# Norms of layers 0 to 2 in portions of two batches, splits moved, attention 2 begun in the MLP

## The diff under test

The steps `n1`, `n2`, `n3`, `n4` are divided: statistics become steps `m1` to `m4` over two batches each, `n` keeps the power on GpSimd, `n3`'s centring becomes `g3`, and `y1` to `y4` take two batches. In attention 2 these steps lie between further attention steps. The mask moves ahead within `FIRST`, as does the first split of the MLP's weights (`w` 4), and the other three (`w` 5 to 7) move into it from attention 1; the splits of layer 2's weights (`w` 2, 3) move to steps 9 and 10 of attention 1; `k1`, `v0` and `v1` of the second half change places; `k2` and `v2` of the second half move from the MLP into attention 1; the first splits of layer 3 (`W3`) move to attention 2's steps 8 to 14. Three score steps and two exponentials of attention 2 move into the MLP's second half. `COPIED_ON_DVE` says which copies of turned probabilities VectorE makes: 3 instead of 8 in layer 1, 10 instead of 16 in layer 2. The waits follow the new steps. In `JOIN_2`, `JOIN_3` and `last_mlp`, `n4` and `y4` are replaced by `norm4` and `scaled4` at the same places.

```diff
@@ -95,20 +95,32 @@
     return [(name, h, 0), (name, h, 1)]
 
 
+def norm4(a, half):
+
+    return [("m4", a, (half, 0)), ("m4", a, (half, 1)), ("n4", a, half)]
+
+
+def scaled4(a, half):
+
+    return [("y4", a, (half, 0)), ("y4", a, (half, 1))]
+
+
 FIRST = (two("c", 0) + [("M", 0, 0)] + two("x", 0) + two("q0", 0) + [("wo", 0, 0), ("w", 0, 0), ("cols", 0, 0), ("s0", 0, 0), ("V", 0, 0)]
-         + two("k1", 0) + [("w", 0, 1)] + two("v0", 0) + [("p0", 0, 0)] + two("v1", 0) + two("c", 1) + two("pv0", 0)
-         + two("x", 1) + [("n1", 0, 0)] + two("q0", 1) + [("y1", 0, 0), ("s0", 1, 0)] + two("z1", 0) + two("k1", 1) + two("q1", 0)
-         + [("bias", 0, 0), ("mask", 0, 0), ("w", 0, 4)])
+         + two("k1", 0) + [("w", 0, 1)] + two("v0", 0) + [("p0", 0, 0), ("mask", 0, 0)] + two("v1", 0) + two("c", 1) + two("pv0", 0) + two("m1", 0)
+         + [("n1", 0, 0)] + two("x", 1) + [("w", 0, 4)] + two("v0", 1) + two("y1", 0) + two("q0", 1) + [("w", 0, 5)] + two("z1", 0)
+         + [("s0", 1, 0), ("q1", 0, 0), ("w", 0, 6), ("v1", 1, 0), ("q1", 0, 1), ("w", 0, 7)])
 
 ATTEND1 = attention_order(1, {
-    0: two("v0", 1), 1: [("p0", 1, 0), ("v1", 1, 0)], 2: two("pv0", 1), 3: [("v1", 1, 1), ("n1", 1, 0), ("w", 0, 2)],
-    4: [("y1", 1, 0), ("w", 0, 3), ("w", 0, 5)], 5: two("z1", 1), 6: two("q1", 1), 7: [("bias", 1, 0)], 8: [("w", 0, 6)], 11: [("w", 0, 7)],
-    13: two("ctx1", 0), 14: [("o1", 0, 0)], 15: [("o1", 0, 1)], 16: [("n2", 0, 0), ("k2", 0, 0)], 17: [("y2", 0, 0), ("k2", 0, 1)],
-    18: [("v2", 0, 0), ("bias", 0, 1)], 19: two("z2", 0), 20: [("cols", 0, 1)]})
-
-MLP_A = mlp_order(0, {0: two("ctx1", 1), 1: [("o1", 1, 0)], 2: [("o1", 1, 1), ("n2", 1, 0)], 3: [("y2", 1, 0), ("cols", 0, 2), ("bias", 1, 1)],
-                      4: [("k2", 1, 0)], 5: [("k2", 1, 1)], 6: [("v2", 1, 0)], 7: two("z2", 1)})
-MLP_B = mlp_order(1, {1: two("x2", 0), 2: [("bias", 0, 2)], 3: [("q2", 0, 0)], 4: [("q2", 0, 1)]})
+    0: [("k1", 1, 0)], 1: [("p0", 1, 0), ("k1", 1, 1)], 2: [("pv0", 1, 0), ("m1", 1, 0)], 3: [("pv0", 1, 1), ("m1", 1, 1), ("n1", 1, 0)],
+    4: [("v1", 1, 1)], 5: two("y1", 1), 6: two("z1", 1), 7: two("q1", 1), 8: [("bias", 0, 0)], 9: [("w", 0, 2)], 10: [("w", 0, 3), ("bias", 1, 0)],
+    11: [("cols", 0, 1), ("cols", 0, 2)], 13: two("ctx1", 0), 14: [("o1", 0, 0), ("m2", 0, 0)], 15: [("o1", 0, 1), ("m2", 0, 1), ("n2", 0, 0)],
+    16: [("k2", 0, 0)], 17: two("y2", 0) + [("k2", 0, 1)], 18: two("z2", 0) + [("v2", 0, 0), ("bias", 0, 1)], 19: [("k2", 1, 0), ("k2", 1, 1)],
+    20: [("v2", 1, 0)]})
+
+MLP_A = mlp_order(0, {0: two("ctx1", 1), 1: [("o1", 1, 0), ("m2", 1, 0)], 2: [("o1", 1, 1), ("m2", 1, 1), ("n2", 1, 0)],
+                      4: two("y2", 1) + [("bias", 1, 1)], 7: two("z2", 1)})
+EARLY_A = {7: [("S", 2, 0)], 8: [("S", 2, 1), ("X", 2, 0)], 9: [("S", 2, 2), ("X", 2, 1)]}
+MLP_B = mlp_order(1, {1: two("x2", 0), 2: [("bias", 0, 2)], 3: [("q2", 0, 0)], 4: [("q2", 0, 1)], **EARLY_A})
 HEADS_ATT = H3 // HG3
 PASSES = 2 * HEADS_ATT
 
@@ -153,29 +165,30 @@
     return order
 
 
-ATTEND2 = attention_order(2, {2: two("x2", 1), 4: [("q2", 1, 0)], 5: [("q2", 1, 1), ("bias", 1, 2)],
-                              21: two("ctx2", 0), 22: [("o2", 0, 0)], 23: [("o2", 0, 1)], 24: [("n3", 0, 0), ("W3", 0, 1)], 25: [("y3", 0, 0)],
-                              26: [("n4", 0, 0), ("W3", 0, 2)], 27: [("y4", 0, 0), ("W3", 0, 0)], 28: [("h3", 0, (0, 0)), ("h3", 0, (0, 1))],
-                              29: [("bias3", 0, 0), ("row3", 0, 0)], 32: [("k3", 0, (0, 0))], 33: [("k3", 0, (1, 0))], 34: [("v3", 0, 0)],
-                              35: [("q3", 0, (0, 0))], 36: [("v3", 0, 1)]})
-JOIN_1 = (two("ctx2", 1) + [("q3", 0, (1, 0)), ("o2", 1, 0), ("o2", 1, 1), ("S3", 0, (0, 0)), ("n3", 1, 0), ("S3", 0, (1, 0)), ("P3", 0, (0, 0)),
-          ("k3", 0, (0, 1)), ("T3", 0, (0, 0)), ("P3", 0, (1, 0)), ("y3", 1, 0), ("k3", 0, (1, 1)), ("PV3", 0, (0, 0)), ("n4", 0, 1), ("W3", 1, 1),
-          ("S3", 0, (0, 1)), ("T3", 0, (1, 0)), ("P3", 0, (0, 1)), ("v3", 0, 2), ("PV3", 0, (1, 0)), ("S3", 0, (1, 1)), ("T3", 0, (0, 1)), ("y4", 0, 1),
+ATTEND2 = [step for step in attention_order(2, {
+    3: two("x2", 1), 5: [("q2", 1, 0)], 6: [("q2", 1, 1), ("bias", 1, 2)], 8: [("W3", 0, 1)], 11: [("W3", 0, 2)], 14: [("W3", 0, 0)], 17: [("row3", 0, 0)],
+    21: two("ctx2", 0), 22: [("o2", 0, 0)], 23: [("o2", 0, 1), ("m3", 0, 0)], 24: [("m3", 0, 1), ("n3", 0, 0)], 25: [("g3", 0, 0)], 26: [("g3", 0, 1)],
+    27: [("y3", 0, 0)], 28: [("y3", 0, 1)], 29: [("m4", 0, (0, 0))], 30: [("m4", 0, (0, 1)), ("n4", 0, 0)], 31: [("y4", 0, (0, 0))],
+    32: [("y4", 0, (0, 1)), ("k3", 0, (0, 0))], 33: [("h3", 0, (0, 0)), ("h3", 0, (0, 1)), ("k3", 0, (1, 0))], 34: [("bias3", 0, 0), ("v3", 0, 0)],
+    35: [("q3", 0, (0, 0))], 36: [("v3", 0, 1)]}) if step not in sum(EARLY_A.values(), [])]
+JOIN_1 = (two("ctx2", 1) + [("q3", 0, (1, 0)), ("o2", 1, 0), ("o2", 1, 1), ("S3", 0, (0, 0)), *two("m3", 1), ("n3", 1, 0), *two("g3", 1), ("S3", 0, (1, 0)), ("P3", 0, (0, 0)),
+          ("k3", 0, (0, 1)), ("T3", 0, (0, 0)), ("P3", 0, (1, 0)), *two("y3", 1), ("k3", 0, (1, 1)), ("PV3", 0, (0, 0)), *norm4(0, 1), ("W3", 1, 1),
+          ("S3", 0, (0, 1)), ("T3", 0, (1, 0)), ("P3", 0, (0, 1)), ("v3", 0, 2), ("PV3", 0, (1, 0)), ("S3", 0, (1, 1)), ("T3", 0, (0, 1)), *scaled4(0, 1),
           ("P3", 0, (1, 1)), ("v3", 0, 3), ("W3", 1, 2), ("PV3", 0, (0, 1)), ("h3", 0, (1, 0)), ("k3", 1, (0, 0)), ("h3", 0, (1, 1)), ("bias3", 0, 1),
           ("T3", 0, (1, 1)), ("k3", 1, (1, 0)), ("q3", 0, (0, 1)), ("PV3", 0, (1, 1)), ("q3", 0, (1, 1)), ("WO3", 0, 0)])
...
...
+COPIED_ON_DVE = {1: (7, 9, 11), 2: range(1, 21, 2)}
...
@@ -252,7 +266,7 @@
 T_FILLS, O_FILLS = [], []
 for step in ORDER:
     if step[0] == "T":
-        T_FILLS += [(("T", step[1], 2 * step[2] + e), "V" if e and step[2] % 2 else "A") for e in range(2)]
+        T_FILLS += [(("T", step[1], 2 * step[2] + e), "V" if e and step[2] in COPIED_ON_DVE[step[1]] else "A") for e in range(2)]
     elif step[0] == "T3":
         T_FILLS.append((step, "A"))
     elif step[0] in T_READERS:
@@ -517,7 +531,8 @@
                 eng.wait_ge(S["T_full"], n + 1)
                 if t < TURNED:
                     if layer == 1:
-                        eng.wait_ge(S["pv0_done"], 2 * HALVES)
+                        if t >= 2:
+                            eng.wait_ge(S["pv0_done"], 2 * (t - 1))
                     else:
                         eng.wait_ge(S["g_used"], HALVES * MT)
                 else:
...
@@ -907,13 +922,12 @@
                     nc.vector.tensor_tensor(dst, bank[:, :, :, 0:d], inv[:, :, :, None].broadcast_to([P, nb, nh, d]),
                                             ALU.mult).then_inc(S["A_dve"], 1)
 
-                def moments(half):
-
-                    at = half * NB
-                    for b in range(at, at + NB):
+                def moments(first):
+
+                    for b in range(first, first + 2):
                         nc.vector.bn_stats(stats[:, b], x_all[:, b]).then_inc(S["vstep"], 1)
-                    step_done(NB)
-                    for b in range(at, at + NB):
+                    step_done(2)
+                    for b in range(first, first + 2):
                         nc.vector.bn_aggr(mv[:, b], stats[:, b]).then_inc(S["var_ready"], 1)
 
                 for step in ORDER:
@@ -1029,33 +1043,32 @@
                             last = nc.vector.scalar_tensor_tensor(out=x_all[:, h * NB + b], in0=Ob[n % 2][:, e * D:(e + 1) * D],
                                                                   scalar=r0[:, h, b:b + 1], in1=x_all[:, h * NB + b], op0=ALU.mult, op1=ALU.add)
                         last.then_inc(S["O_dve"], 1)
-                    elif what in ("n1", "n2"):
-                        if what == "n1":
-                            dve.wait_ge(S["O_dve"], read_by(O_FILLS, O_AT[("pv0", h, 1)] + 1, "V"))
+                    elif what in ("m1", "m2", "m3"):
+                        if what == "m1":
+                            dve.wait_ge(S["O_dve"], read_by(O_FILLS, O_AT[("pv0", h, i)] + 1, "V"))
                         else:
-                            dve.wait_ge(S["A_dve"], read_by(A_FILLS, A_AT[("o1", h, 1)] + 1, "V"))
-                        moments(h)
-                    elif what in ("y1", "y2"):
-                        dve.wait_ge(S["rstd_ready"], count(NORMS, ("n" + what[1], h, 0)))
-                        for b in range(NB):
-                            at = h * NB + b
-                            nc.vector.tensor_scalar(oz[h][:, b], x_all[:, at], mv[:, at, 0:1], rstd[:, at:at + 1], ALU.subtract, ALU.mult
+                            dve.wait_ge(S["A_dve"], read_by(A_FILLS, A_AT[("o1" if what == "m2" else "o2", h, i)] + 1, "V"))
+                        moments(h * NB + 2 * i)
+                    elif what in ("y1", "y2", "y4"):
+                        half, j = i if what == "y4" else (h, i)
```

(47 more changed lines are left out.)

## The program it belongs to

```python
x = x + alpha * (softmax(x Wq^T (ctx Wk^T)^T / 16) ctx Wv^T) Wo^T              # layer 0, one head
h = x + attention(layer_norm(x), ctx, 16 heads of 16) @ cproj_w + cproj_b      # layer 1
x = h + gelu_tanh(layer_norm(h) @ fc_w + fc_b) @ proj_w + proj_b               # its MLP, 256 -> 1024 -> 256
x = layer_norm(x + attention(x, ctx, 32 heads of 8, 8 of keys) @ Wo + bo) * gamma + beta   # layer 2
x = x + attention(layer_norm(x), ctx, 16 heads of 128, bias_k, bias_v) @ wo1 + bo1         # layer 3
x = x + attention(layer_norm(x), ctx, 16 heads of 128, bias_k, bias_v) @ wo2 + bo2
return x + gelu(layer_norm(x) @ w_fc1 + b_fc1) @ w_fc2 + b_fc2
```

## Baseline

| what | value |
| --- | --- |
| median of 3 runs | 951.33 us (951.15 to 952.51) |
| the profiled execution's own time | 950.92 us |
| its span in the trace | 949.1 us |
| mean granted TensorE clock | 0.959 |
| TensorE busy | 876.6 us, 92% of the span |
| VectorE busy | 588.5 us, 62% |
| ScalarE busy | 444.4 us, 47% |
| GpSimd busy | 306.4 us, 32% |

### One profiled run, no edit

How to read it: one execution, slowest core, us unless ns; L and a number is a source line. 1 busy time by engine, 2 the same in 40 slices (tenths; PEclk the granted TensorE clock), 3 DMA queues, 4 the chain that set the end, 5 groups by cost and what they waited for, 6 DMA issues and landing times.

```text
span 949.1 us, 18224 instructions
## 1 busy us (share of the span) xinstructions
PE 876.6 (92%) x6223; PEld 740.6 (78%) x6223; DVE 588.5 (62%) x1935; ACT 444.4 (47%) x1128; POOL 306.4 (32%) x376
## 2 busy tenths in 40 slices
PE   7898899998998897999999999978999999998798
PEld 5765677874555476899999999877998989997697
DVE  3566756645777748566566656765665666565564
ACT  3254642325774533555545554434555454545321
POOL 8144831106664604222222222313232233122210
PEclk9997988998999898999999999989999999999799
DMA  9300000001000100111111101401101101110001
GB/s 274 103 2 1 2 1 1 2 19 38 2 2 1 35 2 22 35 56 41 37 37 57 55 26 35 145 12 46 36 26 52 57 23 35 56 23 1 1 1 45
DMA packets 33577, 34.19 MB, mean 36 GB/s; under 512 B 3286, under 2 KB 32640, under 8 KB 33488
## 3 DMA queue, kind: packets, MB, share of 16 engines
q1 hardware_dynamic: 32144, 31.60, 11.0%
q0 software_dynamic: 1344, 1.44, 0.7%
HBM read 31.97 MB, written 1.05 MB: 35 GB/s over the span
## 4 chain that ended last, share of the span: by engine, by line
PE 66%; DVE 9%; issue 3%; POOL 2%; ACT 2%; DVEq 0%; ACTq 0%; POOLq 0%
PE bank L283 13%; PE bank L284 13%; PE bank L285 13%; PE bank L1425 5%; PE bank L1406 5%; PE bank L1322 3%; PE bank L1412 3%; PE bank L1332 2%; DVE E L888 2%; PE bank L1346 1%; DVE stats L914 1%; PE bank L1352 1%; PE bank L1454 1%; PE bank L1456 1%; PE bank L1455 1%
## 5 line engine op out<-in xcount | busy, mean ns | idle before, releaser
L717 POOL TENSOR_TENSOR E<-E,rs 128x256 f32<-128x256 f32 x128 | 78.7, 615 | 353.0 <-DVE rs L1146 353.0
L825 ACT ACTIVATE E<-bank,nm 128x129 f32<-128x129 f32 x256 | 91.9, 365 | 88.9 <-DVE nm L1140 88.0
L669 POOL TENSOR_TENSOR E<-E,nm 128x512 f32<-128x512 f32 x96 | 97.7, 1040 | 89.1 <-DVE nm L888 89.0
L726 ACT ACTIVATE PT<-bank 128x256 f32<-128x256 f32 (+1 forms) x130 | 50.3, 387 | 124.4 <-PE bank L1412 122.7
L888 DVE CUSTOM_DVE_ANT_0 E<-bank,mask 128x128 f32<-128x128 f32 x384 | 84.8, 286 | 25.0 <-PE bank L1322 25.0
L1146 DVE RECIPROCAL rs<-sum 128x2 f32<-128x2 f32 x128 | 21.2, 166 | 110.0 <-ACT E L825 109.9
L1425 PE MATMUL bank<-PT,v 128*128 128x128 f32 x512 | 80.3, 280 | 4.0 <-DVE v L1132 1.9
L1425 PEld LDWEIGHTS bank<-PT,v 128*128 128x128 f32 x512 | 73.5, 195 | 11.3 <-ACT PT L726 4.4
L789 ACT ACTIVATE E<-E 128x512 f32<-128x512 f32 x96 | 59.2, 629 | 46.8 <-POOL E L669 46.8
L1406 PE MATMUL bank<-kT,qT 128*128 128x129 f32 x512 | 78.9, 277 | 1.6 <-ACT qT L816 1.6
L283 PE MATMUL bank<-w_v,cT 128*128 128x256 f32 x256 | 77.3, 302 | 0.8 <-DVE kT L1122 0.5
(11 more groups left out here) (276 smaller groups left out, 2377.3 us busy)
## 6 DMA issues: line engine op xcount, KB each, us to landing
wst_q<-in_L_xattn_wq_dram SPq DMA_DIRECT2D x16, 256.0 KB, 2.8
wst_k<-in_L_xattn_wk_dram SPq DMA_DIRECT2D x16, 256.0 KB, 3.4
wst_v<-in_L_xattn_wv_dram SPq DMA_DIRECT2D x16, 256.0 KB, 3.6
wo_st<-in_L_xattn_wo_dram SPq DMA_DIRECT2D x16, 256.0 KB, 3.8
v_row<-in_L_xattn_bv_dram SPq DMA_DIRECT2D x16, 128.0 KB, 3.5
bias_v_row<-in_L_xattn_bias_v_dram SPq DMA_DIRECT2D x16, 128.0 KB, 4.2
oz<-in_ctx_dram SPq DMA_DIRECT2D x2, 512.0 KB, 8.9
x_all<-in_x_dram SPq DMA_DIRECT2D x2, 512.0 KB, 12.3
```

The lines of the kernel that those rows point to most:

```text
L669: nc.gpsimd.tensor_tensor(E[:, t % SLOTS], E[:, t % SLOTS], nm[:, t % SLOTS, :, None].broadcast_to([P, 4, P]), ALU.subtract).then_inc(S["s ...
L717: nc.gpsimd.tensor_tensor(e, e, rs3[:, G % EXPS, 0:nb, None].broadcast_to([P, nb, P]), ALU.mult).then_inc(N["P_ready"], 1)
L825: last = nc.scalar.activation(E3[:, G % EXPS, b, :], Sb[G % 2][:, b * T3:(b + 1) * T3], ACT.Exp, scale=SCALE3, bias=nm3[:, G % EXPS, b:b + ...
```

## Forecast, written ahead of the run

TensorE, busy 92% of the span, was taken to bound the kernel. Two thirds of the 26.5 us lost above five steady stretches, 17 us, taken from 951.3 us gave 934 us, range 919 to 947 us.

## On the chip

The edit saved 2.5% of the run time.

The changed kernel takes 928.18 us (median; 927.27 to 931.12) against 951.24 us before: 0.9752 of the time, 95% interval 0.9734 to 0.977, 23.1 us less. The profiled execution took 927.27 us, its span is 925.5 us and the mean granted clock 0.976 (before: 949.1 us, 0.959). TensorE does the same 6223 products, but is busy for 862.7 us and not 876.6 us, since more of them run at the full clock; its idle time falls from 72.5 to 62.8 us.

What follows compares the result with a forecast made beforehand.

Steps and rivals of the forecast that it cites:

- Five stretches: 72-96, 120-144, 216-240, 288-312 and 312-336 us, said to lose 9.0, 5.3, 4.1, 6.6 and 7.7 us, together 32.7 us.
- the steady rate: Middle of attention 2, 264 to 288 us: busy time times granted clock delivers 22.75 us, losing 1.25 us.
- two thirds of that: Estimated share of the 26.5 us lost in layers 0 to 2 that the change wins: 17 us.
- the base: Loss at norm steps, attention starts and the MLP hand-over, above five steady stretches: 26.5 us.
- A wait is paid for twice: In layers 0 to 2 the granted clock falls to 0.72 after waits; this loss is included in the 32.7 us.
- The portions don't all fit into VectorE's gaps: Norm portions between attention steps: VectorE is already busy 18.31 of 24 us in the steady stretch, so not all fit.
- The dependent chain of norms 3 and 4 keeps its length: Norm 3 and norm 4: their dependent chain stays as long; a reason for taking only two thirds of 26.5 us.
- nothing is taken for the second half's norms behind attention 2: Second half's norms behind attention 2 stay nearly as they are; no gain counted.
- The way to a slower kernel: Portions stretch free attention steps; two steady stretches lose 2 x 5.35 us more, giving 962 us; slower by over 0.2%: 0.08.

## Afterwards

### Why the prediction was right, and where it was not

The forecast was 934 us, faster by 17 us; measured are 928.2 us, 23.1 us less. The direction held, for the reason given: TensorE's work is the same 6223 products, and what shrank is the time in layers 0 to 2 in which it waits or runs at a lower clock. Over the span its idle time fell by 9.7 us and its busy time by 13.9 us.

The main cause is VectorE's program order. Before, the pieces of a norm stood together between two attention steps, so that the softening of the next scores came late and the whole pipeline behind it stood still. In the second half of attention 2 the old kernel held VectorE with one step from 298.4 to 305.2 us: statistics, centring and a weight split stood ahead of the softening, which began at 302.90 us, and TensorE's next scores waited for it (start us, us, engine, line, operation, count; the kernel before, VectorE and then TensorE):

```profile
298.86 1.40 DVE L914 BATCH_NORM_STATS2 stats<-x_all 128x6 f32<-128x256 f32 x4
300.29 0.38 DVE L917 BATCH_NORM_AGGREGATE mv<-stats 128x2 f32<-128x6 f32 x4
300.70 1.67 DVE L1052 SCALAR_TENSOR_TENSOR oz<-x_all,mv,rows 128x256 f32<-128x256 f32 x4
302.29 0.69 DVE L1115 TENSOR_TENSOR w_k<-wst_k,w_k 128x512 fp32r<-128x512 f32 x1
302.90 0.28 DVE L888 CUSTOM_DVE_ANT_0 E<-bank,mask 128x128 f32<-128x128 f32 x1
```

```profile
300.33 0.63 PE L1346 MATMUL bank<-PT,v 128*9 128x128 f32 x16
304.72 2.08 PE L1322 MATMUL bank<-k2mB,qT 32*128 32x512 f32 x4 [3.77 <-DVE nm L888]
```

With the steps spread, the longest such wait in this half is 0.9 us, and the stretch from its first to its last score falls from 66.3 to 54.3 us. With only norms 3 and 4 of the first half and three weight splits put together again it takes 64.4 us. With the norm steps spread, but the two portions of each side by side, it takes 56.7 us, so that the halves are the smaller part of it. Part of the 12.0 us is work moved and not saved: norm 4's scaling and transposition now stand behind the last score, and from there to the last output product the changed kernel takes 25.0 us and not 21.0 us. Attention 1 falls from 68.0 to 59.6 us; with the old order of the start, attention 1 and the first half's MLP put back it takes 64.4 us, with VectorE's copies put back 61.9 us.

By the kernel's time, putting that old order back alone cost 8.4 us, putting norms 3 and 4 of the first half together again 4.9 us, leaving out the early start of attention 2 2.4 us and giving VectorE its copies back 1.7 us. Each is uncertain by nearly 3 us, which covers the last two. They add up to 17.4 us of the 23.6 us that the ratio of 0.9752 gives; the rest is within the uncertainty of such a sum.

Point by point:

- *Five stretches lose 26.5 us above the steady rate, and two thirds of that, 17 us, can be won.* The two thirds were the mis-sized term: 23.1 us came, 0.87 of the base. By place the base held where norms were spread: attention 1 was counted with 7.8 us and gained 8.4 us, attention 2 with 14.6 us and gained 14.2 us (from the MLP's last product to attention 2's last output product). The hand-over to the MLP, counted with 4.1 us, gave 0.6 us together with the MLP: keys and values of layer 2 moved into it, and its clock is still 0.86. That the total comes near the base is in part luck: 2.9 us were won ahead of attention 1, where nothing was counted, and 2.5 us were lost behind attention 2.
- *A wait is paid for twice, since the clock falls after it.* This step was mostly not borne out at the one wait where it was tried. With TensorE kept busy by idle transposes through a 3.75 us wait, the scores behind it ran at the full clock (1.13 us, not 2.08 us). That saved TensorE 4.4 us over two steps, but 2.8 us of it went into waiting for VectorE sooner, and the other 1.6 us were lost again when the clock fell after the next waits: the stretch took 64.8 us against 64.4 us. Busy time times granted clock counts loss well, but VectorE set most of the pace. That TensorE's busy time fell by 13.9 us at equal work is a sign of the gain; it does not make the clock its cause.
- *The portions don't all fit into VectorE's gaps.* They don't: VectorE is busy 21.46 of 24 us from 288 to 312 us in the changed kernel, and the waits are 22 short ones instead of 18. Yet the clock stays at 1.00, and the 9.5 us of the 26.5 us that were held back for this were too much: 3.4 us stayed out.
- *The dependent chain of norms 3 and 4 keeps its length, and nothing is taken for the second half's norms behind attention 2.* Nothing came from there: 4.0 us of the spread norms' gain go back between the last score and the last output product, where most of norm 4 now stands, and from there to the end the changed kernel takes 2.5 us longer than before. The kernels with a part taken back take 1.4 to 2.7 us longer there as well; no run shows why.
- *The way to a slower kernel, steady stretches slowed by the portions,* did not come: the steady stretch from 240 to 264 us still has TensorE busy for 22.57 us at a clock of 1.00.

### What to carry to other kernels

When one list orders all engines, look for the engine whose queue holds a long block of side work ahead of the step that the critical engine waits for, and lay its pieces between several steps; the total work of that engine need not fall (VectorE was busy for 588.5 us before and is busy for 588.8 us after). Do not count a low clock behind a wait as a second loss before asking whether TensorE at full speed would only wait sooner for the same engine: here 2.8 of 4.4 us went that way. Do not count a stretch that became shorter without looking at what was moved behind it: with most of norm 4 behind the last score, 4.0 us of the 12.0 us came back there.

### What was not expected of the hardware

VectorE's pieces take longer beside GpSimd's work. The norm's centring of four batches took 1.67 us in one block before, and in two spread blocks 2.28 and 1.54 us after, both while GpSimd subtracts (start us, us, engine, line, operation, shapes, count; the kernel before, then the changed one with VectorE's lines and GpSimd's):

```profile
300.70 1.67 DVE L1052 SCALAR_TENSOR_TENSOR oz<-x_all,mv,rows 128x256 f32<-128x256 f32 x4
```

```profile
283.31 2.28 DVE L1065 SCALAR_TENSOR_TENSOR oz<-x_all,mv,rows 128x256 f32<-128x256 f32 x2
...
287.69 1.54 DVE L1065 SCALAR_TENSOR_TENSOR oz<-x_all,mv,rows 128x256 f32<-128x256 f32 x2
```

```profile
283.09 2.22 POOL L684 TENSOR_TENSOR E<-E,nm 128x512 f32<-128x512 f32 x2
286.51 2.04 POOL L684 TENSOR_TENSOR E<-E,nm 128x512 f32<-128x512 f32 x2 [1.20 <-DVE nm L903]
```

Spreading alone does not do it: with the steps spread and the two portions side by side, the four centrings took 1.66 us again, at a place where GpSimd had nothing to do from 288.88 to 292.54 us:

```profile
289.96 1.66 DVE L1065 SCALAR_TENSOR_TENSOR oz<-x_all,mv,rows 128x256 f32<-128x256 f32 x4
```

The clearest case is in attention 1 of the kernel before: four scalings that take 0.41 us each in the median need 4.23 us, and one of them 2.44 us, while GpSimd subtracts (first VectorE's line, then GpSimd's, then the durations of all 16 such scalings):

```profile
75.43 4.23 DVE L1042 TENSOR_SCALAR oz<-x_all,mv,rstd 128x256 f32<-128x256 f32 x4
```

```profile
74.75 2.08 POOL L669 TENSOR_TENSOR E<-E,nm 128x512 f32<-128x512 f32 x2
76.79 2.39 POOL L674 TENSOR_TENSOR fcw<-fc_raw,fcw 128x1024 fp32r<-128x1024 f32 x1
```

```profile
L1042 DVE TENSOR_SCALAR oz<-x_all,mv,rstd x16: 400/410/2436, 42.3 to 163.2; 128x256 f32<-128x256 f32 x16
```

The 2.44 us begin and end within 0.2 us of GpSimd's operation of 2.39 us. The Trainium skill, page "GPSIMD Engine Reference", section "8. Key points", says that GpSimd shares its SBUF interfaces with VectorE and that it contends with VectorE instructions in a 2-port mode or with two SBUF inputs. The trace agrees that VectorE is held up beside GpSimd, with 2.44 us in place of 0.41 us; which of the two conditions this scaling meets no run shows.

Executions of the same steps also differ in the hand-over from attention 1 to the MLP: in the changed kernel it took 26.9 us, in the kernel without the early start, which has the same steps there, 28.9 us, with a clock that fell to 0.54 and not to 0.72. Why it falls further in one execution was not tried; it may be part of why the times of one kernel spread by up to 0.7%.
